# Eight slots of expert weights, and a third clear behind their loads

## The diff under test

The weight slots grow from four to eight, and `room` with them. Of the three clears, those of `xn_rows` and `y_even_rows` are issued ahead of the slots' loads, that of `y_odd_rows` behind them, with a semaphore of its own, for which only GpSimd waits ahead of its first scatters. To make space, `silu`, `hid` and `hidT` now lie in `attn`, `is_e` and `picked`, tiles of attention and routing.

```diff
-SLOTS = 4
+SLOTS = 8
-        room = sb("room", [P, 2 * B * D])
-        assert SLOTS * (2 * C * I + IC * D) <= 2 * B * D
+        room = sb("room", [P, max(2 * B * D, SLOTS * (2 * C * I + IC * D))])
...
-        silu = sb("silu", [P, I])
-        hid = [sb(f"hid{u}", [P, IP, IC]) for u in range(2)]
-        hidT = [sb(f"hidT{u}", [IP, IC, P]) for u in range(2)]
+        silu = attn[:, :, :].rearrange("p h d -> p (h d)")[:, 0:I]
+        hid = [is_e[:, 4 * u:4 * u + 3, :].rearrange("p k e -> p (k e)").rearrange("p (a c) -> p a c", c=IC) for u in range(2)]
+        hidT = [picked[0:IP, 4 * u:4 * u + 4, :].rearrange("p k e -> p (k e)").rearrange("p (c t) -> p c t", c=IC)
+                for u in range(2)]
...
+        odd_cleared = sem("odd_cleared")
...
+            for rows in (xn_dram, y_even):
+                sp.dma_start(rows.rearrange("(c p) d -> p c d", p=P), zeros[:, :].unsqueeze(1).broadcast_to([P, B, D])
+                             ).then_inc(rows_cleared, 16)
             for s in range(SLOTS):
                 load_expert(s, s)
-
-            for rows in (xn_dram, y_even, y_odd):
-                sp.dma_start(rows.rearrange("(c p) d -> p c d", p=P), zeros[:, :].unsqueeze(1).broadcast_to([P, B, D])
-                             ).then_inc(rows_cleared, 16)
+            sp.dma_start(y_odd.rearrange("(c p) d -> p c d", p=P), zeros[:, :].unsqueeze(1).broadcast_to([P, B, D])
+                         ).then_inc(odd_cleared, 16)
 
             sp.wait_ge(ntiles_ready, 1)
             ntiles = sp.value_load(ntiles_i[0:1, 0:1], min_val=1, max_val=B)
-            sp.wait_ge(rows_cleared, 48)
+            sp.wait_ge(rows_cleared, 32)
...
-            pool.wait_ge(rows_cleared, 48)
+            pool.wait_ge(rows_cleared, 32)
+            pool.wait_ge(odd_cleared, 16)
```

## The computation

```python
W_eff = W.at[token_indices].add(delta); h = W_eff[x]             # width 512
h = h + attention(layernorm(h))                                  # 32 heads, 8 key/value heads
xn = layernorm(h)
scores = softmax(xn @ gate_weight.T)                             # 64 experts
topk_w, topk_idx = top_k(scores, 8); topk_w /= topk_w.sum()
h = h + sum_k topk_w[k] * (silu(xn @ w_gate[e_k]) * (xn @ w_up[e_k])) @ w_down[e_k]   # inner width 192
```

## The kernel as it stood

| what | before |
|---|---|
| time, median of 3 | 678.95 us |
| the profiled execution: its own time, span | 680.88 us, 679.1 us |
| busy: PE, DVE, ACT, POOL | 577.1, 303.5, 164.9, 252.3 us |
| moved by DMA | 124.40 MB, mean 183 GB/s |
| 90 to 115 us: PE busy, DMA share, GB/s | 23.66 of 25 us, 0.98, 377 |
| 400 to 500 us: PE busy, DMA share, GB/s | 93.70 of 100 us, 0.91, 264 |
| 500 to 600 us: PE busy, DMA share, GB/s | 90.64 of 100 us, 0.88, 250 |
| PE waits for gathered rows in the experts' loop | 8.7 us in 15 waits |
| PE waits ahead of the transposes of `hid` (L1247) | 16.5 us in 25 waits |

### Its profile

The page is one execution under the profiler, slowest core; times in us unless marked ns, Lnnn a source line. Parts: engine busy times, 40 slices in busy tenths (PEclk is TensorE's granted clock), DMA queues, the critical chain, the costliest instruction groups (busy, mean ns, idle before and its releaser), DMA issues.

```text
span 679.1 us, 10832 instructions
## 1 busy us (share of the span) xinstructions
PE 577.1 (85%) x2384; PEld 341.2 (50%) x2385; DVE 303.5 (45%) x933; ACT 164.9 (24%) x430; POOL 252.3 (37%) x228
## 2 busy tenths in 40 slices
PE   0589989999999824889999999999999989999768
PEld 0435757576665622455555555555545554445422
DVE  4847767575758663133333333333333333233322
ACT  0305354452726320111111111111111111111102
POOL 2020332405060445244444444444444444344500
PEclk9879997989979975999999999999999999999979
DMA  7102997100000002198989899999988888888266
GB/s 246 54 16 83 294 405 303 39 8 31 15 31 16 16 16 75 41 269 259 263 261 266 249 268 265 269 262 265 261 258 251 260 252 243 242 254 245 30 206 237
DMA packets 62618, 124.40 MB, mean 183 GB/s; under 512 B 16351, under 2 KB 20447, under 8 KB 62480
## 3 DMA queue, kind: packets, MB, share of 16 engines
q1 hardware_dynamic: 45600, 104.13, 47.1%
q0 software_dynamic: 17008, 20.16, 14.2%
HBM read 103.13 MB, written 37.86 MB: 208 GB/s over the span
## 4 chain that ended last, share of the span: by engine, by line
DMA 35%; PE 25%; issue 22%; DVE 10%; POOL 5%; DVEq 1%; POOLq 1%; ACT 1%; SPq 0%; ACTq 0%
DMA y_odd_rows<-wkv_nat,sidx 23%; DMA wo_nat<-xn_rows,gidx 7%; PE bank L1231 5%; PE bank L1254 4%; PE bank L1087 3%; PE bank L1270 2%; POOL expert_lists L486 2%; PE bank L1029 2%; PE bank L1176 2%; PE bank L1218 2%; DMA expert_lists<-list_rec,dest 1%; POOL wo_nat L528 1%; DVE ids_row_i L784 1%; DMA y_even_rows<-wkv_nat,sidx 1%; POOL w_row L475 1%
## 5 line engine op out<-in xcount | busy, mean ns | idle before, releaser
L1231 PE MATMUL bank<-room,wo_nat 128*128 x520 | 180.1, 489 | 3.0 <-SPq L396 2.1
L528 POOL DMA_INDIRECT wo_nat<-xn_rows,gidx x68 | 71.1, 1045 | 186.6 <-DVE wkv_nat L1009 152.9
L1231 PEld LDWEIGHTS bank<-room,wo_nat 128*128 128x128 f32 x520 | 93.5, 190 | 56.1 <-issue 4.2
L1254 PE MATMUL bank<-room,hidT 96*128 x256 | 120.5, 593 | 0.0
L979 DVE SCALAR_TENSOR_TENSOR hid<-bank,lists,silu 128x192 f32<-128x192 f32 x65 | 27.1, 418 | 157.5 <-ACT silu L645 157.5
L645 ACT ACTIVATE silu<-bank 128x192 f32<-128x192 f32 x65 | 21.5, 330 | 283.5 <-PE bank L1231 283.5
L486 POOL DMA_INDIRECT expert_lists<-list_rec,dest x48 | 56.0, 1167 | 36.2 <-DVE my_slot L835 24.0
L1254 PEld LDWEIGHTS bank<-room,hidT 96*128 96x128 f32 x256 | 44.2, 193 | 30.8 <-issue 30.8
L508 POOL DMA_INDIRECT y_even_rows<-wkv_nat,sidx x33 | 52.5, 1592 | 13.8 <-issue 12.4
L1218 PEld LDWEIGHTS bank<-ident,wo_nat 128*128 128x128 f32 x264 | 39.3, 206 | 35.6 <-DMA wo_nat<-xn_rows,gidx 28.4
L508 POOL DMA_INDIRECT y_odd_rows<-wkv_nat,sidx x33 | 52.5, 1592 | 10.3 <-issue 10.0
(11 more groups left out here) (237 smaller groups left out, 608.0 us busy)
## 6 DMA issues: line engine op xcount, KB each, us to landing
room<-in_L_ffn_w_gate_dram SPq DMA_DIRECT2D x64, 384.0 KB, 4.0
room<-in_L_ffn_w_up_dram SPq DMA_DIRECT2D x64, 384.0 KB, 5.4
room<-in_L_ffn_w_down_dram SPq DMA_DIRECT2D x64, 384.0 KB, 8.5
xn_rows<-zeros SPq DMA_DIRECT2D x1, 4096.0 KB, 23.8
y_even_rows<-zeros SPq DMA_DIRECT2D x1, 4096.0 KB, 34.3
y_odd_rows<-zeros SPq DMA_DIRECT2D x1, 4096.0 KB, 30.1
out_dram<-wq_nat SPq DMA_DIRECT2D x16, 256.0 KB, 2.0
room<-y_even_rows SPq DMA_DIRECT2D x3, 512.0 KB, 5.3
```

The costliest lines, as they stand in the source:

```text
L528: nc.gpsimd.indirect_dma_start(xg[u].rearrange("p a c -> p (a c)"), None, xn_dram, bass.IndirectOffsetOnAxis(ap=gidx[u][:, 0:1], axis=0), ...
L1231: last = mm(bank[2 + u][:, 0:2 * I], xgT[u][:, c, :], wgu[:, bass.ds(slot, 1), :, c * I:(c + 1) * I].rearrange("p o w i -> p (o w) i"), st ...
L1254: last = mm(bank[6 + u][:, :], hidT[u][:, c, :], wdn[:, bass.ds(slot, 1), c * D:(c + 1) * D].rearrange("p o n -> p (o n)"), start=(c == 0) ...
```

## Measured

Slower: a run takes 1.8% more time than it did.

The kernel took 688.61 us (median of 4 runs, 687.35 to 691.86) against 678.35 us before (median of 4): a ratio of 1.0182, with a 95% interval of 1.0135 to 1.023. The profiled execution took 689.22 us, its span is 687.4 us. The ratios and intervals go by executions in the fast state alone and need not equal the quotient of the medians beside them, which is 1.0151 here.

The account below looks back on a forecast made before the run. Attention's chain, with one new wait for a store, and TensorE's pace in the experts' loop were taken to bound the kernel. 678.95 + 15.3 - 2.1 - 1.5 = 690.6, stated as 690 us, between 679 and 698.

Parts of the forecast that it names:

- The queue's order: Attention's first tile: its stores, though free of the third clear's semaphore, stand behind eight experts and that clear, landing at 136.6 us.
- The size of the delay: Attention's second tile: VectorE's write of h2 waits for the first tile's store, costing about 15.3 us.
- Nothing but the first tile: Attention's later tiles: SyncE's queue is empty for them, so the wait of about 15.3 us occurs only once.
- The experts' loop: TensorE's loop: four more slots remove 2.1 us of weight waits, and four fewer experts loaded there save 1.5 us.
- The rival: Attention's stores are not held back (landed by 121 us), 8.7 us of gather waits go: near 667 us; faster: chance 0.13.
- The order and the shared tiles: Scatters and reused tiles: the third clear's own wait, near 243 us, is far off, and new aliases add no wait.

## Afterwards

### Why the prediction was right, and which term was mis-sized

The main cause of the loss: attention's first store of `h2` (the tile of rows that VectorE overwrites in the next tile) shares SyncE's queue with the bulk transfers, and four more experts' weights ahead of it made it land at 135.5 us; VectorE may not overwrite `h2` for the second tile before that, and waited 16.5 us once. With four of the eight loads moved behind attention's stores the kernel took 675.26 us instead of 688.61, and with the stores on ScalarE's queue, and nothing else moved, 674.68 us.

- **The queue's order.** It was predicted that the stores stand behind all loads and the third clear, although they no longer wait for that clear's semaphore. This held: the store landed right behind the third clear, 135.5 us behind 134.9 us (136.6 and 134.6 were forecast). The Trainium skill, in "DMA: Bandwidth & Descriptors", section "Queues, rings and completion order", says that SyncE and ScalarE each own a row of rings, one ring on each of the same 16 DMA engines, that an engine takes descriptors in ring order, and that it goes round between the rings packet by packet. The traces agree in the outcome: 25.5 us from issue to landing behind the bulk, 7.4 us on the other queue beside the same bulk; how an engine takes turns between packets is in no view here.
- **The size of the delay, the mis-sized term.** 15.3 us were forecast, from 4.95 us for each expert's weights. The write of `h2` moved from 121.27 to 135.64 us, by 14.4 us, of which 1.2 were there already when the block of clears and loads began, so the new delay is 13.2 us. With two loads fewer ahead the wait was 8.3 us and the new delay, counted the same way, 4.4 us. From the first clear's issue to the third clear's landing the kernel took 53.0, 62.4 and 70.7 us with four, six and eight experts ahead, so an expert costs 4.2 to 4.7 us in the queue, and four more cost 17.7 us instead of 19.8. The wait of 16.5 us is longer than the delay, because VectorE had been idle 3.6 us at this place before, waiting for TensorE; the wait for the store hides that one.
- **Two errors that nearly cancelled.** The forecast gave the two leading clears 21.4 us and the eight experts with the third clear 50.3 us, 71.7 us together, against 70.7 us measured. Its parts were further off: the two clears took 25.1 us (64.1 to 89.2 us) and the rest 45.6 us. The first clear landed 14.2 us after its issue and the second 10.9 us behind the first, so by an estimate from these two some 3.3 us are a start that the block pays once. In the kernel before, the block began with the four experts, so its start lay in the 19.8 us read for them, and the forecast doubled it with them; if it was as long there, they come to some 4.1 us each without it. That the third clear's time came out within 0.3 us is luck, as the block also began 1.2 us later.
- **Nothing but the first tile.** It was predicted that later tiles find an empty queue. The second tile's store landed in 2.0 us, and the wait occurs once.
- **The experts' loop.** A gain of 2.1 us (TensorE's wait for weights) and 1.5 us (fewer loads in the loop) was forecast, so 3.6 us. The wait did go: no view of a run with eight slots shows it, but with four slots and the new order it was 0.7 us too, so it is worth 0.7 to 2.1 us. No row gives the 1.5 us. And the loop as a whole doesn't settle the term: it took 368.3 us before and 363.4 us after in the two profiles, and 362.8 us with the new order and four slots. TensorE's matmuls filled 91 to 94% of the loop before, by stretches (the prediction read 93 to 97%). Eight slots without the delay were 0.9972 of the time before, with an interval of 0.9927 to 1.0017, so a gain of 3.6 us is possible and none is too. This term of the sum stays open.
- **The rival** that the stores are not held back fell, as did its further gain: TensorE's waits for gathered rows went from 8.7 to 13.5 us and those ahead of the transposes of `hid` from 16.5 to 11.1 us, in sum 25.2 and 24.6 us. In the other runs the sum was 20.8 us with four slots and 22.2 to 23.9 us with eight. Eight slots did not take these waits away.
- **The order and the shared tiles.** It was predicted that the third clear's own wait and the new aliases cost nothing. With four slots and all the rest of the change the kernel took 677.13 us, 1.0009 of the time before (0.9968 to 1.0049).

The sum came out near the measured time (690 against 688.61) with the delay taken about 2 us too long and a loop gain that isn't shown. It forecast 11.7 us more than before, and the medians differ by 10.3 us, less than the new delay of 13.2 us. What gave the rest back is not shown to be the change. In the profiles the lag behind the kernel before shrinks from 14.4 us at the second tile's `h2` to 10.8 us at the fourth's: there VectorE waited 3.5 and 3.3 us for TensorE in the third and fourth tile before, and 1.0 us in each after. The granted clock was 0.69 from 150 to 160 us before and 1.00 after. But the four-slot run had 1.00 in that stretch and waits of 1.0 us too, and with four loads moved behind the stores the waits were 3.3 and 1.0 us. So the gain doesn't go with the slots. A difference of a few us between two single profiles needs a second profile before it is explained.

### What to carry to other kernels

A semaphore that is taken off a store does not take the store out of the queue: count the bytes issued ahead of it on the same queue and compare the time when they have landed with the time at which its buffer is needed again. Here that slack was 4.8 us with four experts ahead and each expert more took 4.2 to 4.7 us. A cost per transfer that is read from the first stretch of a burst includes the burst's start; take it from the difference of two bursts or from transfers further back. Put small stores that a tight loop waits for on a queue of their own, or bulk prefetches behind them where the DMA engines idle.

### What the runs showed of the hardware beyond that

The issue of a 256 KB store behind the bulk kept SyncE for 16.72 us after the change, for 17.09 us with six experts ahead and for 15.54 us with four; into an empty queue it took 0.33 us. The second queue's store had to share the engines with the bulk and landed in 7.4 us, between the 2.0 us of an idle stretch and the 25.5 us behind the bulk. Stretches of clears, which write DRAM from on-chip memory, moved 377 to 403 GB/s (kernel before, between 83 and 114 us), stretches of loads of weights 274 to 291 GB/s (kernel after, between 93 and 124 us), with the DMA engines 97% busy or more in each, so a byte of weights holds the queue longer than a byte of a clear.
